# Two query tiles per values visit in the first attention, with a third buffer for transposed probabilities

## The chip, the cores and the metric

The kernel runs on one core of one Trainium2 chip. Its engines are TensorE (PE, with its weight loads shown apart as PEld), VectorE (DVE), ScalarE (ACT), GpSimd (POOL) and SyncE (SP), which here only issues DMAs. The metric is the device time of one execution in microseconds; the time given for a kernel is the median of its runs.

## The reference, cut to what matters

Four layers follow each other on x of 2 x 1024 tokens with 128 features: a causal attention with 16 heads of 64, a mixture of experts, a second attention with heads of 8, and a ternary feed-forward layer. Each one is normalised before and after, and added to x. The change lies in the first attention:

```python
q, k, v = (proj(wq), proj(wk), proj(wv))
scores = jnp.einsum('bhqd,bhkd->bhqk', q, k) * scale
scores = jnp.where(causal, scores, -jnp.inf)
probs = jax.nn.softmax(scores, axis=-1)
out = jnp.einsum('bhqk,bhkd->bhqd', probs, v)
...
x = x + _layernorm(_L0_attn_ref(_layernorm(x, axis=-1), ...), axis=-1)
```

## The kernel before, in words

The first attention (`attention(0)` on each engine) goes through 8 pairs of heads (c), and for each pair through the two batches (b, a "half" each) and the 8 query tiles of 128 queries. In the first half of a pair the tiles come in the order 0, 4, 1, 5, 2, 6, 3, 7, in the second one reversed: 7, 3, 6, 2, 5, 1, 4, 0. A group g is one query tile of one pair, an item i one of its two heads, so there are 128 groups and 256 items. A query tile qt has qt + 1 key tiles because of the causal mask.

What happens to an item:

- `scores(i)` on PE (L1256) writes one of the two score tiles pS; it waits until the maximum of item i - 2 has read that tile.
- `maximum(i)` on DVE (L983) adds the mask, finds the row maximum and puts the scores into one of three `probs` buffers.
- `exponential(i)` on ACT (L742) makes the probabilities, with the row sums beside them.
- The transposes on PE (L1295) turn the probabilities 128 x 128 at a time into PSUM, up to four tiles to a "round". Three PSUM banks pT serve all rounds in turn, the projections of the next head pair too (L1166, L1170), so round r waits for the copy of round r - 3.
- The copies into PT (L722 on ACT, L1025 on DVE) alternate between the engines by the number of the round; a projection's copy is ACT's (L670, L678).
- `values(k, g, i)` on PE (L1218) multiplies PT with V for both heads of the group, each head in its own 64 columns of the array, into columns 0 to 127 of the PSUM tile pO. `outputs(g)` on DVE (L942) copies that to attnT.

Every engine works in program order. The order on PE, per two groups, is: scores of two items, transposes of an older item, values of an older group, transposes of the next item; then the same again. On ACT the exponential of item i stands ahead of the copy of item i - 2; on DVE an output copy stands ahead of the maximum of its step. The copies into PT, which has two buffers, wait until the values of the group two earlier are done (the counter `o`). A visit of `values` waits for the output copy of the group before (the counter `n`) and for all copies up to two items back.

At the start of each half, `turn` (L1192) transposes the reciprocals of the row sums of the half before into columns 128 to 255 of pO, DVE copies them out (L891), SP writes them to DRAM and reads them back spread over partitions (`spread`, L435 and L442), and POOL multiplies the half's outputs with them (L629). After the last half the output projection (L1330, 256 matmuls) starts with the first batch and waits for POOL's last multiplication before the second batch. DVE normalises the result and POOL adds it to X (L559), the input x in SBUF, which is loaded at the kernel's start.

Of the kernel before, what the change touches and what calls it, by code (L numbers as in the profile page):

```python
# [23 lines left out]
P = 128  # L24
# [3 lines left out]
ST = S // P  # L28
# [5 lines left out]
HPC = P // DH0  # L34
# [12 lines left out]
TBANKS = 3  # L47
# [3 lines left out]
QUEUED = 4  # L51
# [143 lines left out]
def build(nc, x, w0, wo0, router_w, router_b, w1, b1, w2, b2, wl1, wo1, fast_bT, w_fc, w_proj, uT, v, gate,  # L195
          consts, rotary, out):
    with ExitStack() as ctx:
# [44 lines left out]
        rot = [at(96, "rot0", [P, 4, S]), at(16, "rot1", [P, 4, S])]  # L242
        PT1 = at(96, "PT1", [P, 2, HPG, S])
        parts0 = at(136, "parts0", [P, 2, PARTS, S], BF16)
        yn2 = at(132, "yn2", [P, 2, TPB, D])
# [12 lines left out]

        X = sb("X", [P, NT, D])
        xnT = sb("xnT", [P, T])  # L260
        stats = sb("stats", [P, 2, NT, 6])
# [56 lines left out]


        ld_x, ld_c = [sem(f"ld_x{j}") for j in range(NB)], sem("ld_c")  # L320
        ld_w0, ld_w = sem("ld_w0"), sem("ld_w")
# [68 lines left out]
        def _(sp):  # L390
# [72 lines left out]
            for c in range(CH0):  # L463
                halves(c, 1)
                if c > 0:
                    spread(2 * c - 1)
                if c + 1 < CH0:
                    sp.wait_ge(A[0]["t"], plan.projection(c, 1, 2, 1) + 1)
                    sp.dma_start(w0s[:, :, :], w0[c + 1, :, :, :]).then_inc(ld_w0, 16)
                spread(2 * c)  # L470
                if c + 1 < CH0:
                    halves(c + 1, 0)
            spread(B * CH0 - 1)

# [181 lines left out]
        def _(act):  # L656
# [43 lines left out]
            def attention(k):  # L700
                a, plan = A[k], L[k]
                PT = PT0 if k == 0 else PT1
                def rounds_out(i):
                    for r in plan.at_step[i]:
# [17 lines left out]
                        nc.scalar.copy(PT[:, g % 2, h, k0 * P:(k0 + nk) * P], pT[r % TBANKS][:, 0:nk * P])\  # L722
                            .then_inc(a["cp_act"], 1)
# [105 lines left out]
        def _(dve):  # L829
# [57 lines left out]
            def copy_turned(half):  # L887
                dve.wait_ge(turned, half + 1)
                if half >= 1:
                    dve.wait_ge(factors_out, 16 * half)  # L890
                nc.vector.tensor_copy(factorsT[:, :], pO[0:HPC * ST, P:2 * P]).then_inc(turned_copied, 1)  # L891

# [39 lines left out]
            def attention(k, put):  # L932
                a, plan = A[k], L[k]
                PT = PT0 if k == 0 else PT1
# [57 lines left out]
                for i in range(plan.n + QUEUED + 2):  # L992
# [23 lines left out]
                    for r in plan.at_step[i]:  # L1016
# [5 lines left out]
                        dve.wait_ge(a["t"], r + 1)  # L1022
                        if gg >= 2:
                            dve.wait_ge(a["o"], gg - 1)
                        nc.vector.tensor_copy(PT[:, gg % 2, hh, k0 * P:(k0 + nk) * P], pT[r % TBANKS][:, 0:nk * P])\  # L1025
                            .then_inc(a["cp_dve"], 1)
# [22 lines left out]
            nc.vector.tensor_scalar(half_down[:, :], wsc[:, :], -0.5, None, ALU.mult).then_inc(q_d, 1)  # L1049
            attention(0, lambda c, b, qt: attnT[:, b, c, qt * P:(qt + 1) * P])  # L1050
            copy_turned(CH0 * B - 1)
# [102 lines left out]
        def _(pe):  # L1154
# [33 lines left out]
            def turn(half):  # L1188
                pe.wait_ge(dens_inverted, half + 1)
                if half >= 1:  # L1190
                    pe.wait_ge(turned_copied, half)
                nc.tensor.transpose(pO[0:HPC * ST, P:2 * P], rden0[:, :, :].rearrange("p h t -> p (h t)"), ident)\  # L1192
                    .then_inc(turned, 1)

            def values(k, g, i):

                a, plan = A[k], L[k]
                w = P // plan.heads
                PT = PT0 if k == 0 else PT1
                c, b, qt = plan.order[g]  # L1200
                if g >= 1:
                    pe.wait_ge(a["n"], g)
# [8 lines left out]
                for kt in range(qt + 1):  # L1211
                    for h in range(plan.heads):
                        if k == 0:
                            v, rows = V0[:, b, kt, h * w:(h + 1) * w], slice(h * w, (h + 1) * w)
                        else:
                            head = c * HPG + h
                            v, rows = V1[:, b * ST + kt, head * DH1:(head + 1) * DH1], slice(h * w, h * w + DH1)
                        m = nc.tensor.matmul(pO[rows, 0:P], v, PT[:, g % 2, h, kt * P:(kt + 1) * P],  # L1218
                                             start=(kt == 0), stop=(kt == qt), skip_group_check=True)
                m.then_inc(a["o"], 1)  # L1220

            def attention(k):
# [42 lines left out]
                for i in range(plan.n + QUEUED + 1):  # L1265
# [228 lines left out]
```

## Time and profile before

| | us |
|---|---|
| median of 3 runs | 1220.84 |
| lowest and highest run | 1219.69, 1224.03 |
| span of the profiled execution | 1218.3 |
| first attention, about | 30 to 545 of the span |
| one pair of heads in it, from one `turn` to the next but one | 64.92 |

The profiled execution shows its span alone, from the first to the last instruction; it is 2.5 us below the median of the runs. A timeline row gives start, duration, engine, line, operation, tiles, shapes and how many instructions of that kind follow each other; a bracket tells how long the engine was idle before, and what ended that. Matmuls overlap, so the distance from one start to the next is what an instruction costs PE, and its own duration is longer. One multiplication of a values visit appears as two instructions, so a visit for 3 key tiles and 2 heads shows 12.

### The profile page before, as it was taken

How to read it: one execution, taken by the hardware profiler on the slowest of the kernel's cores; microseconds unless marked ns; L12 is line 12 of the kernel's file. 1: busy time of each engine (PE TensorE's matmuls, PEld its weight loads, DVE VectorE, ACT ScalarE, POOL GpSimd, SP SyncE). 2: the span in 40 equal slices, each digit the busy share in tenths (PEclk: the TensorE clock that was granted, in tenths of full speed). 3: DMA queues.
4: the chain of work that ended last, by engine and by line, in shares of the span. 5: the costliest groups of instructions: out<-in, count | busy, mean ns of one | idle time of the engine just before them, and what ended most of it. 6: DMA issues, size and time to landing. Idle time of an engine off the chain costs nothing.

```text
span 1218.3 us, 27937 instructions
## 1 busy us (share of the span) xinstructions
PE 1101.8 (90%) x10106; PEld 835.3 (69%) x10106; DVE 862.1 (71%) x2486; ACT 814.3 (67%) x1915; POOL 349.4 (29%) x345
## 2 busy tenths in 40 slices
PE   5999999999999999999899995988888888888866
PEld 3787878888878788889577663665556556556645
DVE  6655656565656565656423647999999999999964
ACT  3666676667666666750234443998889989989943
POOL 1884645546464545504000302010000000000033
PEclk8999999999999999999699996997999999999989
DMA  6222222222232232200111044022310202100001
GB/s 164 60 70 65 75 62 60 58 77 67 60 75 72 71 77 71 70 20 21 40 35 36 27 142 62 1 41 88 66 30 17 45 2 45 31 16 6 2 5 35
DMA packets 35322, 62.87 MB, mean 52 GB/s; under 512 B 4811, under 2 KB 18147, under 8 KB 35187
## 3 DMA queue, kind: packets, MB, share of 16 engines
q1 hardware_dynamic: 35186, 61.09, 20.7%
q8 instruction: 82, 1.34, 0.4%
q14 instruction: 54, 0.43, 0.1%
HBM read 27.39 MB, written 7.47 MB: 29 GB/s over the span
## 4 chain that ended last, share of the span: by engine, by line
PE 57%; DVE 18%; issue 11%; ACT 6%; POOL 5%; DMA 2%; SPq 1%; ACTq 0%; POOLq 0%; DVEq 0%
PE pT L1295 12%; PE pO L1218 12%; PE pS L1256 10%; DVE Zb L973 9%; PE pS L1362 5%; PE pT L1166 3%; ACT probs L742 3%; DVE Sm L988 3%; PE pT L1375 3%; PE pS L1330 2%; PE pT L1170 2%; ACT PT L722 1%; PE pS L1461 1%; DVE stats L833 1%; POOL Kl L609 1%
## 5 line engine op out<-in xcount | busy, mean ns | idle before, releaser
L1295 PE MATMUL pT<-cst,probs 128*128 128x128 f32 x2304 | 367.1, 286 | 53.7 <-ACT probs L742 50.5
L1295 PEld LDWEIGHTS pT<-cst,probs 128*128 128x128 f32 x2304 | 255.9, 142 | 148.5 <-ACT probs L742 100.1
L742 ACT ACTIVATE probs<-probs,nmax 128x128 f32<-128x128 f32 (+7 forms) x256 | 198.7, 776 | 130.5 <-DVE nmax L983 129.6
L722 ACT COPY PT<-pT 128x512 f32<-128x512 f32 (+3 forms) x576 | 263.8, 481 | 15.5 <-PE pT L1295 14.5
L983 DVE CUSTOM_DVE_ANT_0 probs<-pS,causal_wide 128x128 f32<-128x128 f32 (+7 forms) x256 | 192.2, 751 | 91.4 <-PE pS L1256 83.8
L1218 PE MATMUL pO<-PT,V 128*64 128x128 f32 (+1 forms) x4608 | 233.4, 281 | 1.9 <-DVE attnT L942 1.1
L742 ACT ACTIVATE probs<-Sm,nmax 128x128 f32<-128x128 f32 (+7 forms) x256 | 199.5, 779 | 51.3 <-DVE nmax L988 46.4
L1218 PEld LDWEIGHTS pO<-PT,V 128*64 128x64 f32 (+1 forms) x4608 | 181.2, 114 | 35.5 <-issue 20.1
L973 DVE TENSOR_SCALAR Zb<-pS 128x128 bf16<-128x128 f32 (+7 forms) x256 | 192.7, 753 | 12.8 <-PE pS L1262 12.4
L988 DVE CUSTOM_DVE_ANT_0 Sm<-pS,Zb 128x128 f32<-128x128 f32 (+7 forms) x256 | 193.4, 755 | 4.5
L566 POOL TENSOR_TENSOR rstd<-rstd,power 128x4 f32<-128x4 f32 x32 | 32.6, 1019 | 533.3 <-DVE rstd L840 533.3
L1025 DVE COPY PT<-pT 128x256 f32<-128x256 f32 (+3 forms) x192 | 100.0, 521 | 116.0 <-PE pT L1295 114.7
L1256 PE MATMUL pS<-Kh,Qs 128*128 128x512 f32 (+2 forms) x384 | 158.9, 423 | 5.9 <-DMA Kl<-Kl 5.9
L1256 PE MATMUL pS<-Kl,Qs 128*128 128x512 f32 (+2 forms) x384 | 128.8, 344 | 0.0
L1256 PE MATMUL pS<-KS,QS 72*128 72x512 bf16 (+3 forms) x384 | 108.3, 336 | 16.5 <-DVE nmax L988 8.5
L1256 PEld LDWEIGHTS pS<-Kh,Qs 128*128 128x128 f32 x384 | 73.3, 191 | 26.5 <-issue 20.4
L1256 PEld LDWEIGHTS pS<-Kl,Qs 128*128 128x128 f32 x384 | 73.5, 191 | 20.3 <-issue 14.6
L783 ACT ACTIVATE hT<-pS,b1s 128x512 f32<-128x512 f32 x64 | 43.8, 687 | 61.9 <-PE pS L1362 61.9
L609 POOL TENSOR_TENSOR Kl<-raw,Kh 64x512 fp32r<-64x512 f32 x60 | 76.5, 1275 | 4.8
L609 POOL TENSOR_TENSOR Ql<-raw,Qs 64x512 fp32r<-64x512 f32 x60 | 76.5, 1275 | 4.8
L1122 DVE SCALAR_TENSOR_TENSOR acc<-pT,router,acc 128x128 f32<-128x128 f32 x112 | 31.5, 345 | 63.0 <-PE pT L1375 63.0
L629 POOL TENSOR_TENSOR attnT<-attnT,wq_t 128x1024 f32<-128x1024 f32 x16 | 38.2, 2391 | 117.5 <-DMA wq_t<-factors 116.9
(189 smaller groups left out, 1337.9 us busy)
## 6 DMA issues: line engine op xcount, KB each, us to landing
wq_t<-factors SPq DMA_DIRECT2D x32, 256.0 KB, 4.0
Qs<-Ql SPq DMA_DIRECT2D x30, 256.0 KB, 3.8
Kh<-Kh SPq DMA_DIRECT2D x30, 256.0 KB, 3.6
Kl<-Kl SPq DMA_DIRECT2D x30, 256.0 KB, 4.6
split_q<-parts SPq DMA_DIRECT2D x18, 256.0 KB, 3.5
KS<-split_k SPq DMA_DIRECT2D x24, 192.0 KB
QS<-split_q SPq DMA_DIRECT2D x8, 512.0 KB
w1s<-in_w SPq DMA_DIRECT2D x16, 128.0 KB, 2.3
```

The lines of the kernel that those rows point to most:

```text
L609: i = pool.tensor_tensor(low[h], source[rows[h], :], high[h].bitcast(F32), ALU.subtract)
L722: nc.scalar.copy(PT[:, g % 2, h, k0 * P:(k0 + nk) * P], pT[r % TBANKS][:, 0:nk * P])\
L742: nc.scalar.activation(probs[:, i % NPROB, 0:n], src[:, 0:n], ACT.Exp, bias=nmax[:, i % 4:i % 4 + 1], scale=-1.0, accum_out=total).then_in ...
L783: nc.scalar.activation(hT[:, m % 2, f, j * BANK:(j + 1) * BANK], bank[u % 4 if m < E else u % 2], ACT.Gelu, bias=b1s[:, m % E, f:f + 1]).t ...
L973: nc.vector.tensor_scalar(Zb[:, i % NMASK, 0:n], pS[i % 2][:, 0:n], 0.0, MASKED, ALU.is_equal, ALU.mult).then_inc(a["z"], 1)
L983: nc.vector.tensor_tensor_reduce(probs[:, i % NPROB, 0:n], pS[i % 2][:, shift(k, qt):shift(k, qt) + n], causal_wide[:, S - n:S], -1.0, 3e3 ...
L988: nc.vector.tensor_tensor_reduce(Sm[:, i % NMASK, 0:n], pS[i % 2][:, 0:n], Zb[:, i % NMASK, 0:n], -(DH1 ** -0.5), 3e38, ALU.add, ALU.min, ...
L1025: nc.vector.tensor_copy(PT[:, gg % 2, hh, k0 * P:(k0 + nk) * P], pT[r % TBANKS][:, 0:nk * P])\
L1218: m = nc.tensor.matmul(pO[rows, 0:P], v, PT[:, g % 2, h, kt * P:(kt + 1) * P], start=(kt == 0), stop=(kt == qt), skip_group_check=True)
L1256: m = nc.tensor.matmul(pS[i % 2][:, (off + c0) * P:(off + c1) * P], lhs, keys[:, b if k == 0 else half % 2, h, c0 * P:c1 * P], start=(n == 0),
L1295: m = nc.tensor.transpose(pT[r % TBANKS][:, kt * P:(kt + 1) * P], probs[:, item % NPROB, (k0 + kt) * P:(k0 + kt + 1) * P], ident)
L1362: nc.tensor.matmul(bank[u % 4 if m < E else u % 2], w1s[:, m % 2, f * P:(f + 1) * P], xnT[:, j * BANK:(j + 1) * BANK], start=True, stop=Tr ...
```

## The change

In the first attention PE no longer visits `values` for an even group; at the visit of the odd group it does both, the even and the odd one, which are tiles t and t + 4 of the same pair and batch. They go to columns 0 to 127 and 128 to 255 of pO, and `turn` moves to columns 256 to 383. The wait for the output copy is made once per two groups. DVE copies both tiles with one instruction of 2 x 128 columns. The probabilities of a group now stay longer, so a third PT buffer is added, which lies in the memory of X; the copies wait for the group three earlier. X is therefore loaded from DRAM once more when all values are done (a wait on `o`, then one DMA of 1 MB), ahead of the last `spread` on SP, and POOL waits for it before the first addition. The second attention keeps its order.

```diff
+        PTs1 = [PT1[:, 0, :, :], PT1[:, 1, :, :]]
...
+        PTs0 = [PT0[:, 0, :, :], PT0[:, 1, :, :], X[:, :, :].rearrange("p (h t) d -> p h (t d)", h=HPC)]
...
+            sp.wait_ge(A[0]["o"], len(L[0].order))
+            sp.dma_start(X[:, :, :], x.rearrange("(n p) d -> p n d", p=P)).then_inc(ld_x_again, 16)
             spread(B * CH0 - 1)
...
+                        if k == 1:
+                            pool.wait_ge(ld_x_again, 16)
...
-                        if g >= 2:
-                            act.wait_ge(a["o"], g - 1)
+                        if g >= len(PT):
+                            act.wait_ge(a["o"], g - len(PT) + 1)
...
                     if k == 0:
+                        if g % 2 == 0:
+                            return
                         dve.wait_ge(a["o"], g + 1)
-                        if g % ST == 0 and g > 0:
+                        if g % ST == 1 and g > 1:
                             copy_turned(g // ST - 1)
-                        nc.vector.tensor_copy(put(*plan.order[g]), pO[:, 0:P]).then_inc(a["n"], 1)
+                        nc.vector.tensor_copy(put(*plan.order[g]),
+                                              pO[:, 0:2 * P].rearrange("p (a q) -> p a q", a=2)).then_inc(a["n"], 2)
...
-                if g >= 1:
+                at_col = qt // (ST // 2) * P if k == 0 else 0
+                if g >= 1 and (k == 1 or g % 2 == 0):
                     pe.wait_ge(a["n"], g)
...
                     if plan.ends_group(i - QUEUED):
-                        values(k, plan.group(i - QUEUED), i)
+                        g = plan.group(i - QUEUED)
+                        if k == 1:
+                            values(k, g, i)
+                        elif g % 2 == 1:
+                            values(k, g - 1, i)
+                            values(k, g, i)
```

PE, at the change from the first half of a pair to the second: the transposes of the two heads of tile 7 (eight key tiles, two rounds each) behind the first scores of the second half. First the kernel before; the bracket names the counters that a row waits for (a0_cp_act and a0_cp_dve are the copies, a0_p the exponentials).

```order
L1295 MATMUL pT<-cst,probs 128x128 [waits a0_cp_dve,a0_p]
L1295 MATMUL pT<-cst,probs 128x128 x3
L1295 MATMUL pT<-cst,probs 128x128 [waits a0_cp_act]
L1295 MATMUL pT<-cst,probs 128x128 x3
L1218 MATMUL pO<-PT_55,V_54 64x128 [waits a0_cp_dve,a0_cp_act,a0_n]
L1218 MATMUL pO<-PT_55,V_54 64x128 x7
L1295 MATMUL pT<-cst,probs 128x128 [waits a0_cp_dve,a0_p]
L1295 MATMUL pT<-cst,probs 128x128 x3
L1295 MATMUL pT<-cst,probs 128x128 [waits a0_cp_act]
L1295 MATMUL pT<-cst,probs 128x128 x3
L1166 MATMUL pT<-xnT,w0s 128x512 [waits ld_w0,a0_cp_dve]
```

The same place after the change:

```order
L1311 MATMUL pT<-cst,probs 128x128 [waits a0_cp_dve,a0_p]
L1311 MATMUL pT<-cst,probs 128x128 x3
L1311 MATMUL pT<-cst,probs 128x128 [waits a0_cp_act]
L1311 MATMUL pT<-cst,probs 128x128 x3
L1311 MATMUL pT<-cst,probs 128x128 [waits a0_cp_dve,a0_p]
L1311 MATMUL pT<-cst,probs 128x128 x3
L1311 MATMUL pT<-cst,probs 128x128 [waits a0_cp_act]
L1311 MATMUL pT<-cst,probs 128x128 x3
L1176 MATMUL pT<-xnT,w0s 128x512 [waits ld_w0,a0_cp_dve]
```

The values between the two items' transposes are gone, so four rounds of transposes and a projection stand in a row, and the fourth round waits for ACT's copies.

PE, in the second half of a pair: the transposes of the first head of tile 5 (six key tiles) and what stands behind them. First the kernel before.

```order
L1295 MATMUL pT<-cst,probs 128x128 [waits a0_cp_act,a0_p]
L1295 MATMUL pT<-cst,probs 128x128 x3
L1295 MATMUL pT<-cst,probs 128x128 [waits a0_cp_dve]
L1295 MATMUL pT<-cst,probs 128x128
L1218 MATMUL pO<-PT_55,V_54 64x128 [waits a0_cp_dve,a0_cp_act,a0_n]
L1218 MATMUL pO<-PT_55,V_54 64x128 x5
```

The same place after the change, where pO<-X reads the third PT buffer:

```order
L1311 MATMUL pT<-cst,probs 128x128 [waits a0_cp_act,a0_p]
L1311 MATMUL pT<-cst,probs 128x128 x3
L1311 MATMUL pT<-cst,probs 128x128 [waits a0_cp_dve]
L1311 MATMUL pT<-cst,probs 128x128
L1229 MATMUL pO<-X,V_54 64x128 [waits a0_cp_dve,a0_cp_act,a0_n]
L1229 MATMUL pO<-X,V_54 64x128 x13
L1229 MATMUL pO<-PT_55,V_54 64x128 [waits a0_cp_dve,a0_cp_act]
L1229 MATMUL pO<-PT_55,V_54 64x128 x5
```

The visit now has the values of tiles 6 and 2 one behind the other; before, those of tile 6 had been done ahead of the projection and the scores.

SP, at the end of the first attention, from the last spread but one, before:

```order
L435 DMA factors<-factorsT 16x128
L442 DMA wq_t<-factors 64x1024 x2
L435 DMA factors<-factorsT 16x128
L442 DMA wq_t<-factors 64x1024 x2
L476 DMA wo1s<-in_wo 128x128
```

The same place after the change:

```order
L438 DMA factors<-factorsT 16x128
L445 DMA wq_t<-factors 64x1024 x2
L477 DMA X<-in_x 128x16x128
L438 DMA factors<-factorsT 16x128
L445 DMA wq_t<-factors 64x1024 x2
L481 DMA wo1s<-in_wo 128x128
```

The load of X stands ahead of the last write and read of the factors.

## Rows read from the trace of the kernel before

**Rows 1.** Windows, one pair of heads; per engine busy us (instructions), then PEclk, DMA share, GB/s.

```profile
265.16:330.08 64.92, 64.80 (x580) 52.63 (x578) 39.56 (x110) 43.59 (x100) 34.92 (x35) 1.00 0.28 70
```

**Rows 2.** Timeline, PE: start us, us, engine, line, operation, out<-in, shapes, count.

```profile
309.52 0.93 PE L1295 MATMUL pT<-cst,probs 128*128 128x128 f32 x7
310.38 0.88 PE L1218 MATMUL pO<-PT,V 128*64 128x128 f32 x12
311.19 0.98 PE L1295 MATMUL pT<-cst,probs 128*128 128x128 f32 x7
311.93 0.48 PE L1256 MATMUL pS<-Kh,Qs 128*128 128x512 f32 x1
```

**Rows 3.** Timeline, weight loads of the same visit, idle before and releaser in brackets.

```profile
310.38 0.64 PEld L1218 LDWEIGHTS pO<-PT,V 128*64 128x64 f32 x12 [0.17 <-issue]
```

**Rows 4.** Groups by form, 30 to 541 us: busy, mean ns, idle before <-releaser.

```profile
L942 DVE COPY attnT<-pO 128x128 f32<-128x128 f32 x125 | 35.1, 281 | 0.0
...
L1025 DVE COPY PT<-pT 128x256 f32<-128x256 f32 x34 | 14.4, 425 | 15.5 <-PE pT L1295 15.5
```

**Rows 5.** Waits, 30 to 541 us: who waited for whom, total us, times, longest.

```profile
PEld pO L1218 <- ACT raw L670: 2.8, 8, 0.4
...
PEld pO L1218 <- DVE attnT L942: 1.4, 6, 0.2
```

**Rows 6.** Timeline, last pair of heads, where no projection lies between the transposes.

```profile
517.41 0.57 ACT L722 COPY PT<-pT 128x512 f32<-128x512 f32 x1
...
518.03 0.66 PE L1295 MATMUL pT<-cst,probs 128*128 128x128 f32 x4 [0.36 <-ACT PT L722]
```

**Rows 7.** Timeline, seven-tile transposes: exponential and first copy beside rows 2.

```profile
310.00 0.72 ACT L742 ACTIVATE probs<-probs,nmax 128x512 f32<-128x512 f32 x1 [0.45 <-DVE nmax L983]
...
310.71 0.56 ACT L722 COPY PT<-pT 128x512 f32<-128x512 f32 x1
```

**Rows 8.** Timeline, six tiles and eight tiles: transposes, and ACT's copy of their first round.

```profile
300.85 0.82 PE L1295 MATMUL pT<-cst,probs 128*128 128x128 f32 x6
...
301.92 0.57 ACT L722 COPY PT<-pT 128x512 f32<-128x512 f32 x1
...
318.42 1.04 PE L1295 MATMUL pT<-cst,probs 128*128 128x128 f32 x8
...
320.17 0.57 ACT L722 COPY PT<-pT 128x512 f32<-128x512 f32 x1
```

**Rows 9.** Timeline, reversed half: transposes, second exponential, projection's copy, values.

```profile
339.19 0.49 PE L1295 MATMUL pT<-cst,probs 128*128 128x128 f32 x3
...
340.99 0.94 ACT L742 ACTIVATE probs<-probs,nmax 128x768 f32<-128x768 f32 x1
...
341.29 0.55 PE L1295 MATMUL pT<-cst,probs 128*128 128x128 f32 x3
...
342.77 0.59 ACT L678 COPY V<-pT 128x512 f32<-128x512 f32 x1 [0.76 <-PE pT L1170]
...
343.80 0.88 PE L1218 MATMUL pO<-PT,V 128*64 128x128 f32 x12
```

**Rows 10.** Timeline, reversed half, last but one pair of tiles: transposes and second maximum.

```profile
347.39 0.38 PE L1295 MATMUL pT<-cst,probs 128*128 128x128 f32 x2
...
347.91 0.82 DVE L983 CUSTOM_DVE_ANT_0 probs<-pS,causal_wide 128x640 f32<-128x640 f32 x1
```

**Rows 11.** Timeline, end of the first attention: output projection, spread, rescaling, addition to X.

```profile
545.55 28.81 PE L1330 MATMUL pS<-wo0s,attnT 128*128 128x128 f32 x256
...
546.05 0.31 SPq L435 DMA_DIRECT2D factors<-factorsT  x1
...
552.04 2.35 POOL L629 TENSOR_TENSOR attnT<-attnT,wq_t 128x1024 f32<-128x1024 f32 x1 [16.42 <-DMA wq_t<-factors]
...
557.16 1.27 POOL L559 TENSOR_TENSOR X<-X,yn 128x512 f32<-128x512 f32 x1 [1.48 <-DVE yn L846]
```

**Rows 12.** DMA issues, 0 to 20 us: count, KB each, median us to landing.

```profile
X<-in_x SPq DMA_DIRECT2D x4, 256.0 KB, 4.1
```

More of the change, by code:

```diff
@@ L317, in build @@
                 pT[0][:, :], pT[1][:, :], pT[2][:, :], pO[:, :]]
+        ld_x_again = sem("ld_x_again")
         ld_x, ld_c = [sem(f"ld_x{j}") for j in range(NB)], sem("ld_c")
@@ L701, in attention @@
                 a, plan = A[k], L[k]
-                PT = PT0 if k == 0 else PT1
+                PT = PTs0 if k == 0 else PTs1
                 def rounds_out(i):
@@ L719, in rounds_out @@
                         h, g = plan.items[item][3], plan.group(item)
-                        if g >= 2:
-                            act.wait_ge(a["o"], g - 1)
-                        nc.scalar.copy(PT[:, g % 2, h, k0 * P:(k0 + nk) * P], pT[r % TBANKS][:, 0:nk * P])\
+                        if g >= len(PT):
+                            act.wait_ge(a["o"], g - len(PT) + 1)
+                        nc.scalar.copy(PT[g % len(PT)][:, h, k0 * P:(k0 + nk) * P], pT[r % TBANKS][:, 0:nk * P])\
                             .then_inc(a["cp_act"], 1)
@@ L890, in copy_turned @@
                     dve.wait_ge(factors_out, 16 * half)
-                nc.vector.tensor_copy(factorsT[:, :], pO[0:HPC * ST, P:2 * P]).then_inc(turned_copied, 1)
+                nc.vector.tensor_copy(factorsT[:, :], pO[0:HPC * ST, 2 * P:3 * P]).then_inc(turned_copied, 1)
             def second_norm(what, j):
@@ L933, in attention @@
                 a, plan = A[k], L[k]
-                PT = PT0 if k == 0 else PT1
+                PT = PTs0 if k == 0 else PTs1
                 def outputs(g):
                     if k == 0:
+                        if g % 2 == 0:
+                            return
                         dve.wait_ge(a["o"], g + 1)
-                        if g % ST == 0 and g > 0:
+                        if g % ST == 1 and g > 1:
                             copy_turned(g // ST - 1)
-                        nc.vector.tensor_copy(put(*plan.order[g]), pO[:, 0:P]).then_inc(a["n"], 1)
+                        nc.vector.tensor_copy(put(*plan.order[g]),
+                                              pO[:, 0:2 * P].rearrange("p (a q) -> p a q", a=2)).then_inc(a["n"], 2)
                     else:
@@ L1022, in attention @@
                         dve.wait_ge(a["t"], r + 1)
-                        if gg >= 2:
-                            dve.wait_ge(a["o"], gg - 1)
-                        nc.vector.tensor_copy(PT[:, gg % 2, hh, k0 * P:(k0 + nk) * P], pT[r % TBANKS][:, 0:nk * P])\
+                        if gg >= len(PT):
+                            dve.wait_ge(a["o"], gg - len(PT) + 1)
+                        nc.vector.tensor_copy(PT[gg % len(PT)][:, hh, k0 * P:(k0 + nk) * P], pT[r % TBANKS][:, 0:nk * P])\
                             .then_inc(a["cp_dve"], 1)
@@ L1049, in _ @@
             nc.vector.tensor_scalar(half_down[:, :], wsc[:, :], -0.5, None, ALU.mult).then_inc(q_d, 1)
-            attention(0, lambda c, b, qt: attnT[:, b, c, qt * P:(qt + 1) * P])
+            attention(0, lambda c, b, qt: attnT[:, b, c, :].rearrange("p (a t q) -> p t a q", a=2, t=ST // 2)[:, qt % (ST // 2), :, :])
             copy_turned(CH0 * B - 1)
@@ L1191, in turn @@
                     pe.wait_ge(turned_copied, half)
-                nc.tensor.transpose(pO[0:HPC * ST, P:2 * P], rden0[:, :, :].rearrange("p h t -> p (h t)"), ident)\
+                nc.tensor.transpose(pO[0:HPC * ST, 2 * P:3 * P], rden0[:, :, :].rearrange("p h t -> p (h t)"), ident)\
                     .then_inc(turned, 1)
@@ L1198, in values @@
                 w = P // plan.heads
-                PT = PT0 if k == 0 else PT1
+                PT = PTs0 if k == 0 else PTs1
                 c, b, qt = plan.order[g]
-                if g >= 1:
+                at_col = qt // (ST // 2) * P if k == 0 else 0
+                if g >= 1 and (k == 1 or g % 2 == 0):
                     pe.wait_ge(a["n"], g)
@@ L1217, in values @@
                             v, rows = V1[:, b * ST + kt, head * DH1:(head + 1) * DH1], slice(h * w, h * w + DH1)
-                        m = nc.tensor.matmul(pO[rows, 0:P], v, PT[:, g % 2, h, kt * P:(kt + 1) * P],
+                        m = nc.tensor.matmul(pO[rows, at_col:at_col + P], v, PT[g % len(PT)][:, h, kt * P:(kt + 1) * P],
                                              start=(kt == 0), stop=(kt == qt), skip_group_check=True)
```

## The prediction, made before the run

> **What bounds the kernel now.** I read the windows first, then the timeline of TensorE (PE) in the first attention, then the lists of waits and the rows of ACT beside it. One pair of heads takes 64.92 us, and PE is busy in 64.80 of them at its full granted clock of 1.00 (2.4 GHz), while DVE has 39.56 and ACT 43.59 [rows 1]. So from 30 to 545 us PE is one gapless chain, and eight times 64.92 is 519 us. Each thing that leaves this chain is gained in full, and each wait that enters it is paid in full. The waits it has now are small: the values visits wait 2.8 us in total for ACT's copies of projections and 1.4 us for output copies [rows 5].
>
> Why ACT and DVE never hold PE up is the important part. Between the two transposes of a pair of items stands a values visit. While PE multiplies there, ACT and DVE do the maximum, the exponential and the copies that PE needs next. The change takes every second one of these visits away and puts its work into the next visit, twice as long.
>
> **What it removes.** A visit has a price beside its multiplications. Seven transposes followed by the scores take 311.93 - 311.19 = 0.74 us, or 0.106 us each. The same seven followed by values take 310.38 - 309.52 = 0.86 us, so going in costs 0.12 us [rows 2]. The visit lasts 311.19 - 310.38 = 0.81 us [rows 2], its twelve weight loads 0.64 us [rows 3], so coming out costs 0.17 us. Together 0.29 us; 64 of 128 visits go, which gives 64 x 0.29 = 18.6 us. All of it is on the path. The row of the weight loads shows the cause: the loader stands idle for 0.17 us with nothing that it waits for, where the width of the weights changes from 128 to 64 columns [rows 3]. The Trainium skill, TensorEngine Tiling (Array Packing), section Key Properties, says that a change of the tiling mode drains the engine, though a change of the tile within a mode doesn't. By that rule the second half of a joint visit is free of the price; the row agrees for the way in, and no row here has two groups in one visit.
>
> DVE has 64 copies of 256 columns instead of 128 of 128 columns: 128 x 0.281 - 64 x 0.425 = 8.8 us less, with the price of 256 columns taken from the PT copies [rows 4]. DVE isn't the bound, so I count nothing for it. If PE came to wait for DVE everywhere, it would be worth up to those 8.8 us. The output copy's wait of PE, 1.4 us, mostly goes [rows 5].
>
> **What it adds: waits behind ACT, in the half without values.** Three PSUM banks serve the transposes, so round r waits for the copy of round r - 3. Two items with five or more key tiles have two rounds each; with no values between them four rounds stand in a row, and the fourth needs the copy of the first. By the order this copy is ACT's, and on ACT it stands behind the next exponential, which stands behind a maximum and the scores. That this wait is real, the kernel before shows at one place, in the last pair, which has no projection to fill PE's time: PE starts a round at 518.03, and ACT's copy ends at 517.41 + 0.57 = 517.98 [rows 6].
>
> I set the new order against the rows, since the scores, maximum, exponential and first copy keep their places:
>
> - Seven key tiles: the first transposes start at 309.52 [rows 2], so without the values the fourth round would be due after 7 + 4 transposes, at 309.52 + 11 x 0.106 = 310.69. The exponential runs from 310.00, the copy from 310.71 to 311.27 [rows 7]. PE waits 0.6 us.
> - Six: due at 300.85 + 10 x 0.106 = 301.91, copy done at 302.49 [rows 8]. Again 0.6 us.
> - Eight: due at 318.42 + 12 x 0.106 = 319.69, copy done at 320.74 [rows 8]. 1.05 us.
> - Five: I take 0.6 us as in the two beside it, bounded by 0 and 1.05.
> - Reversed half, the values of tiles 6 and 2 together: PE now goes from 339.19 + 3 x 0.106 = 339.51 straight to what started at 341.29. From there to the values were 343.80 - 341.29 = 2.51 us, so it arrives at 342.02. The visit needs the projection's copy, which ACT can only begin after the exponential from 340.99 to 341.93 and which takes 0.59 us [rows 9]; 342.52 plus the signal. 0.55 us.
> - Reversed half, tiles 4 and 0: after four transposes from 347.39, at 347.81, and one head's scores of about 0.3 us (an estimate), the next scores need the maximum that ends at 347.91 + 0.82 = 348.73 [rows 10]. 0.6 us.
> - The first two blocks of the reversed half come out near zero; I put 0.3 us for both, bounded by 0 and 1.
>
> Sum: 0.6 + 0.6 + 1.05 + 0.6 + 0.55 + 0.6 + 0.3 = 4.3 us per pair of heads, and 8 x 4.3 = 34.4 us. The doubled visit can't pay any of it back: ACT and DVE get ahead and then idle there, because there are only two score tiles, but PE has no idle time to give up.
>
> The waits of today (4.2 us [rows 5]) may vanish into these. On the other side the restart after a wait isn't free; I put it at 0 to 0.1 us for some 64 waits. I let the two cancel.
>
> **The third buffer and the load of X.** The buffer itself costs no instruction and its wait for the values three groups back is always long past. X's 1 MB goes out when the values end, ahead of the last write and read of the factors. The output projection runs from 545.55 for 28.81 us and needs the second batch after half of it, at 559.96; the last factors are written at 546.05, and POOL's multiplication ends at 552.04 + 2.35 = 554.39 [rows 11]. So 5.6 us of delay are hidden. The four loads of X at the kernel's start, 1 MB in all, land 4.1 us after their issue in the median [rows 12]. If the factors wait behind X for that long, nothing is late; if the 1 MB goes through as four such loads one after another, 16.4 us, PE waits 10.8 us. I take the former, since the four at the start were on the way together. POOL's first addition to X starts at 557.16 [rows 11], some 12 us after the load's issue; this wait is covered unless the load takes three times the 4.1 us. The wait also stands on SP ahead of the last spread alone, and everything else there is past.
>
> **Sum.** 34.4 - 18.6 = +15.8 us, rounded to +15. The profiled execution would have a span of 1218.3 + 15 = 1233 us; the median of the runs stands 2.5 us above the span, so I predict 1236 us. Low end of the terms: no wait in the reversed half and none at five tiles, 2.25 x 8 = 18 us, less 18.6 and 4.2, or 1216. High end: 5.5 us per pair (the five-tile wait at 1.05, 1 us more in the reversed half), 44 us, less 18.6, and 5 us for restarts: 1251.
>
> **The rivals.**
>
> 1. The waits shrink to about half, because ACT's queue moves forward with the missing visits (ACT has 21 us free per pair [rows 1]). For it: an exponential may start sooner where it waited for other work. Against it: at seven tiles the bracket shows the exponential already waiting for the maximum, not for ACT's queue [rows 7]. It gives 17.2 - 18.6, about 1220: no change.
> 2. Faster: the waits don't come at all and only the switches count. The mechanism would be that ACT's first copy is done before PE's fourth round; it decides in the forward half, from the point where the chain of scores, maximum, exponential and copy is 0.6 us shorter than the rows have it. It gives 1220.8 - 18.6 = 1202. Rows 6 speak against it. The Trainium skill's rule on the drain, by itself, gives this time. The same page, section PSUM Bottleneck, warns that copies out of PSUM may become the bound when TensorE gets faster, and the round at 518.03 agrees with that.
> 3. Slower still, by a load of X that holds up the last factors: 10.8 us more, 1247.
> 4. The change doesn't do what it says: each group's values still pay the switch, since each waits for the copies' counters anew. Then 18.6 us of gain are missing, 1255.
>
> **How the numbers follow.** My forecast 0.60, rival 1 0.13, rival 2 0.13, rival 3 0.08, rival 4 0.06. The range from 1216 to 1250 takes in the forecast with its terms, rivals 1 and 3; it leaves out rivals 2 and 4. A measurement of this kernel can tell about 0.5%, 6 us, from no change. Faster by more: rival 2, 0.13. Within: rival 1 and the low edge of the forecast, 0.15. Slower: the rest, 0.72.
>
> **What would show it.** Right: the first attention lasts some 15 us longer; PE has 64 fewer gaps before values; the list of waits has transposes waiting for ACT's PT copies with some 25 us, eight of them near 1 us, where it had next to none, and values waiting for a projection's copy, near 0.5 us each; a pair of heads takes about 66.9 us. Wrong: a pair of heads at or under 64.9 us; or PE waiting in the output projection for POOL; or a gap of 0.17 us between the two groups of one visit.

## The result, and the profile after

| | before | after |
|---|---|---|
| median of the runs | 1220.26 us (1219.29 to 1224.03) | 1245.95 us (1243.69 to 1247.16) |
| ratio to before | | 1.0198, 95% interval 1.0171 to 1.0224 |
| profiled execution, span | 1218.3 us | 1245.4 us |
| one pair of heads | 64.92 us | 67.15 us |
| last turn of the first attention (the start of its TensorE step) | 545.43 us | 564.11 us |
| from there to the transposes of the fourth normalised block | 38.22 us | 41.39 us |

The change makes the kernel about 2% slower (1.7 to 2.2%); 1236 us was predicted. Here is the page after, the span and the engines' totals (busy us, share, instructions):

```profile
span 1245.4 us, 27926 instructions
...
PE 1101.2 (88%) x10106; PEld 842.2 (68%) x10106; DVE 854.5 (69%) x2422; ACT 811.8 (65%) x1915; POOL 349.3 (28%) x345
```

PE does the same 10106 instructions in nearly the same busy time, but its share falls from 90% to 88%: on balance the added time is idle time. The window of one pair of heads says so too; beside [rows 1] it is 2.2 us longer while PE is busy 1.1 us less:

```profile
282.80:349.95 67.15, 63.73 (x579) 52.68 (x577) 38.45 (x99) 43.11 (x100) 34.66 (x35) 1.00 0.28 67
```

The list of waits from 30 to 575 us (who waited for whom, total us, times, longest) answers to [rows 5]:

```profile
PEld pO L1229 <- issue: 14.7, 57, 0.7
PEld pT L1311 <- ACT PT L729: 16.3, 22, 1.1
...
PEld pS L1267 <- DVE nmax L993: 10.4, 27, 0.8
PEld pT L1311 <- ACT X L729: 9.4, 12, 1.1
...
PEld pO L1229 <- ACT raw L677: 3.5, 7, 0.5
```

In the kernel before, the same list had, beside [rows 5]:

```profile
PEld pO L1218 <- issue: 19.6, 112, 0.2
PEld pT L1295 <- ACT PT L722: 2.4, 10, 0.6
```

"PT" and "X" are the PT buffers' two places, so the transposes (L1311) wait 25.7 us for ACT's copies; 25 us had been predicted as a sign, and the terms of its sum make 8 x 2.85 = 22.8. The visits with idle time ahead of them and nothing named that they wait for ("issue") fall from 112 to 57, of 128 and 64 visits in all. The timeline of the weight loads of one pair shows where the loader now waits (idle before and releaser in brackets):

```profile
285.58 1.54 PEld L1229 LDWEIGHTS pO<-PT,V 128*64 128x64 f32 x28 [0.71 <-issue]
292.14 0.19 PEld L1267 LDWEIGHTS pS<-Kh,Qs 128*128 128x128 f32 x1 [0.61 <-DVE nmax L993]
297.00 0.19 PEld L1267 LDWEIGHTS pS<-Kh,Qs 128*128 128x128 f32 x1 [0.24 <-DVE nmax L993]
300.87 0.19 PEld L1267 LDWEIGHTS pS<-Kh,Qs 128*128 128x128 f32 x1 [0.24 <-issue]
303.33 0.14 PEld L1311 LDWEIGHTS pT<-cst,probs 128*128 128x128 f32 x1 [0.64 <-ACT X L729]
311.16 0.20 PEld L1311 LDWEIGHTS pT<-cst,probs 128*128 128x128 f32 x2 [0.67 <-ACT PT L729]
320.29 0.31 PEld L1311 LDWEIGHTS pT<-cst,probs 128*128 128x128 f32 x3 [0.68 <-ACT PT L729]
330.11 0.42 PEld L1311 LDWEIGHTS pT<-cst,probs 128*128 128x128 f32 x4 [1.14 <-ACT X L729]
342.08 0.19 PEld L1267 LDWEIGHTS pS<-Kh,Qs 128*128 128x128 f32 x1 [0.32 <-DVE nmax L993]
343.73 2.60 PEld L1229 LDWEIGHTS pO<-PT,V 128*64 128x64 f32 x48 [0.44 <-ACT raw L677]
```

ACT's timeline has, just ahead of the first of these rows:

```profile
284.94 0.57 ACT L685 COPY V<-pT 128x512 f32<-128x512 f32 x1
```

The rounds at 303, 311, 320 and 330 us are the fourth ones at five, six, seven and eight key tiles. Three other rows need care:

- At 285.58 stand the values of tiles 6 and 2. The list names no releaser, but ACT's copy of a projection ends at 284.94 + 0.57 = 285.51, and in each of the seven places like this one such a copy ends 0.07 us before the load. So this is the wait for a projection's copy. The way into a visit has 0.17 us of the 0.71 anyway [rows 3]; 0.54 us are new.
- At 297.00 the 0.24 us are no new wait, although the maximum is named: behind a projection the loader idles 0.24 us also where it waits for nothing, as at 300.87. Of the 27 places where scores wait for the maximum 16 have these 0.24 us. They make 3.8 of the 10.4 us, so 6.6 are new.
- At 343.73 the values stand behind the turn. There the kernel before waited too, 2.8 us in 8 places [rows 5], against 3.5 us in 7 now; 0.7 us are new, 0.1 of them here.

Together this pair has 0.64 + 0.67 + 0.68 + 1.14 + 0.54 + 0.61 + 0.32 + 0.1 = 4.7 us of new waits, where the prediction had 4.3.

The PE timeline of one joint visit, with the transposes behind it:

```profile
333.64 1.09 PE L1229 MATMUL pO<-PT,V 128*64 128x128 f32 x16
334.56 1.92 PE L1229 MATMUL pO<-X,V 128*64 128x128 f32 x32
336.41 1.09 PE L1311 MATMUL pT<-cst,probs 128*128 128x128 f32 x8
```

From the first group's start to the second's it is 0.92 us for 16 instructions, 0.057 us each; the second group takes 1.85 us for 32, 0.058 us each, coming out included. In the loads there is no idle time at this place either. So nothing is lost between the groups.

Last the end of the first attention, beside [rows 11]: the issues (SPq), POOL, and the transposes of the fourth normalised block (L1361).

```profile
563.61 0.82 SPq L477 DMA_DIRECT2D X<-in_x  x1
...
564.22 28.81 PE L1346 MATMUL pS<-wo0s,attnT 128*128 128x128 f32 x256
...
564.73 1.84 SPq L438 DMA_DIRECT2D factors<-factorsT  x1
570.39 1.14 SPq L445 DMA_DIRECT2D wq_t<-factors  x2
...
575.03 2.35 POOL L636 TENSOR_TENSOR attnT<-attnT,wq_t 128x1024 f32<-128x1024 f32 x1 [17.03 <-DMA wq_t<-factors]
577.35 1.04 POOL L573 TENSOR_TENSOR rstd<-rstd,power 128x4 f32<-128x4 f32 x1
578.42 1.37 DVE L853 TENSOR_SCALAR yn<-pS,mv,rstd 128x128 f32<-128x128 f32 x4 [5.18 <-POOL rstd L573]
...
605.50 1.12 PE L1361 MATMUL pO<-cst,xn 128*128 128x128 f32 x4 [4.07 <-DVE xn L853]
```

The output projection runs through in 28.81 us as before. But the write of the factors, issued behind X, is followed by their read only 5.66 us later (1.40 us before: 546.05 and 547.45), so POOL's multiplication ends 13.27 us behind the last turn instead of 8.96. The first power for the normalisation (L573) stands behind it on POOL, and DVE then waits for that power for 5.18 us.

### The profile page after: what moved, and what is told of

It reads as the page before. It is cut to its first block, busy times and chain, and to the rows that moved or that the text cites. A ratio compares the mean times of both kernels' runs of the same rounds, so it can differ in the third digit from the quotient of the medians.

```text
span 1245.4 us, 27926 instructions
## 1 busy us (share of the span) xinstructions
PE 1101.2 (88%) x10106; PEld 842.2 (68%) x10106; DVE 854.5 (69%) x2422; ACT 811.8 (65%) x1915; POOL 349.3 (28%) x345
## 4 chain that ended last, share of the span: by engine, by line
PE 52%; DVE 20%; issue 16%; ACT 7%; DMA 2%; POOL 1%; SPq 1%; DVEq 0%; ACTq 0%; POOLq 0%
PE pO L1229 13%; PE pT L1311 10%; DVE Zb L983 9%; PE pS L1267 9%; PE pS L1378 4%; PE pT L1176 4%; ACT probs L749 3%; DVE Sm L998 3%; PE pT L1391 3%; PE pT L1180 2%; ACT PT L729 2%; DVE probs L993 1%; PE pS L1477 1%; DVE stats L840 1%; DMA KS<-split_k 1%
## 5 line engine op out<-in xcount | busy, mean ns | idle before, releaser
L1311 PE MATMUL pT<-cst,probs 128*128 128x128 f32 x2304 | 362.4, 286 | 73.0 <-ACT probs L749 50.2
L1311 PEld LDWEIGHTS pT<-cst,probs 128*128 128x128 f32 x2304 | 256.5, 143 | 165.3 <-ACT probs L749 92.1
L729 ACT COPY PT<-pT 128x512 f32<-128x512 f32 (+3 forms) x512 | 231.2, 478 | 43.1 <-PE pT L1311 41.8
L573 POOL TENSOR_TENSOR rstd<-rstd,power 128x4 f32<-128x4 f32 x32 | 32.6, 1019 | 537.5 <-DVE rstd L847 537.5
L1229 PE MATMUL pO<-PT,V 128*8 128x128 f32 (+1 forms) x3832 | 174.9, 279 | 3.8 <-issue 2.5
L1229 PEld LDWEIGHTS pO<-PT,V 128*8 128x8 f32 (+1 forms) x3832 | 140.9, 109 | 22.0 <-issue 10.5
L1035 DVE COPY PT<-pT 128x512 f32<-128x512 f32 (+3 forms) x128 | 66.5, 520 | 89.5 <-PE pT L1311 88.3
```

The lines of the kernel that those rows point to most:

```text
L729: nc.scalar.copy(PT[g % len(PT)][:, h, k0 * P:(k0 + nk) * P], pT[r % TBANKS][:, 0:nk * P])\
L1035: nc.vector.tensor_copy(PT[gg % len(PT)][:, hh, k0 * P:(k0 + nk) * P], pT[r % TBANKS][:, 0:nk * P])\
L1229: m = nc.tensor.matmul(pO[rows, at_col:at_col + P], v, PT[g % len(PT)][:, h, kt * P:(kt + 1) * P], start=(kt == 0), stop=(kt == qt), skip_ ...
L1311: m = nc.tensor.transpose(pT[r % TBANKS][:, kt * P:(kt + 1) * P], probs[:, item % NPROB, (k0 + kt) * P:(k0 + kt + 1) * P], ident)
```

## The experiments

Theory 1 is the prediction's: what the joint visits save in switches, waits behind ACT take back, because four rounds of transposes now stand in a row. Rivals: the joint visit is dear by itself; DVE's copies decide; the load of X decides. Each run is given as its median, its ratio to the kernel before on the same chip, and the ratio's 95% interval.

**Loading X earlier.** The load waits for two groups fewer, which have long read the third buffer by then:

```diff
-            sp.wait_ge(A[0]["o"], len(L[0].order))
+            sp.wait_ge(A[0]["o"], len(L[0].order) - 2)
```

> The changed kernel with one edit: the load of X waits for 126 groups of values in place of 128; the last two groups don't read the third buffer. Theory 1 (the 1 MB delays the last factors, and POOL's late multiplication holds up the normalisation behind it): POOL's last multiplication ends about 9 us after the last turn as before the change, not 13.3 us; the fourth block of transposes of the normalised x starts about 38 us after it, not 41.4 us; the time falls by about 3 us from 1246, to 1243. Rival (the 8 us that the attention doesn't explain are all shifts of the clock in later stages): that distance stays at 41.4 us or the time stays at 1246.

1241.35 us, 1.0169 (1.0134 to 1.0204). The last turn stays (564.3 us), POOL's multiplication ends 10.94 us behind it instead of 13.27, and the fourth block's transposes stand at 39.2 us instead of 41.39. X was still on its way when the factors' write was issued (560.15 and 564.92 us; X lands 6.5 us after its issue), so the effect is smaller than a full undoing. The time fell by 4.6 us, more than these 2.2; the account below has the rest.

**ACT copies ahead of the exponential**, in the half of the items that lost its values:

```diff
-                    if k == 0:
+                    if k == 0 and i % (2 * HPC) < HPC:
+                        rounds_out(i)
+                        exponential(i)
+                    elif k == 0:
                         exponential(i)
                         rounds_out(i)
```

> The changed kernel with one edit on ACT: in the two steps of each four that have no values visit, the copy of an older item's transposes stands ahead of the exponential, not behind it. Theory 1 (PE waits because the copy that frees a PSUM bank stands behind the exponential on ACT): the waits of transposes for ACT's copies fall from 25.7 us to under 8 us, a pair of heads takes 64 to 65 us instead of 67.2, and the time falls by 18 to 25 us, to 1221 to 1228. Rival (PE waits because without values between them maximum and exponential themselves come too late): the waits only change their name, to transposes waiting for exponentials and scores for maxima, and the time stays within 5 us of 1246.

1225.06 us, 1.0022 (0.9999 to 1.0045): 20.9 us come back from an edit that moves nothing but ACT's order. The waits from 30 to 575 us in this kernel:

```profile
PEld pS L1270 <- DVE nmax L996: 10.0, 22, 1.1
PEld pT L1314 <- ACT PT L729: 3.4, 11, 0.4
PEld pO L1232 <- ACT raw L677: 2.8, 1, 2.8
PEld pT L1314 <- ACT X L729: 1.6, 5, 0.4
```

The transposes' 25.7 us have become 5.0. The place with eight key tiles, where the fourth round had waited 1.14 us, now has all its rounds in one row of the timeline, with ACT's copy of the first round ahead of the next exponential:

```profile
317.06 1.93 PE L1314 MATMUL pT<-cst,probs 128*128 128x128 f32 x16
317.70 0.59 ACT L729 COPY X<-pT 128x512 f32<-128x512 f32 x1 [2.44 <-PE pT L1314]
...
318.18 1.15 ACT L749 ACTIVATE probs<-probs,nmax 128x1024 f32<-128x1024 f32 x1
```

One pair of heads takes 63.86 us, 1.06 below the kernel before: with the waits for copies gone, part of the switches' gain shows. The scores' wait for the maximum, 10.0 us in the list, is untouched and is a part of what is still missing.

**The visits apart again**, with the copies together: the first group's values ahead of the step's transposes, the second's behind them.

```diff
-                            values(k, g, i)
+                            late = (g, i)
 ...
+                    if late:
+                        values(k, *late)
```

> The changed kernel with one edit on PE: the two groups are still done in the same step, but the transposes of the next item stand between them, so that PE changes to the values and back twice, as often as before the change. What PE waits for ahead of the first group stays as it is. Theory 1 (a change of the weights' width costs 0.29 us in and out together, and the joint visit saves 64 of them): 14 to 18.6 us longer than the changed kernel, about 1262. Rival (the joint visit still pays, since each group waits for the copies' counters anew): no change from 1246.

1263.64 us, 1.0341 (1.0307 to 1.0375): 17.7 us more than the changed kernel. The window of one pair, where PE is busy 2.5 us more than with the change and the pair is 2.5 us longer:

```profile
282.80:352.49 69.69, 66.25 (x580) 52.66 (x578) 38.79 (x101) 42.91 (x102) 34.93 (x34) 1.00 0.27 65
```

Eight added visits in 2.5 us make 0.32 us each, where the prediction read 0.29. This is the whole price of a visit at this place, where many of the added ones stand right behind a projection. The list of waits puts the loader's idle time ahead of 21 of those, 0.76 us each, down to ACT's copies; but the same 0.76 us stand ahead of 8 more with nothing to wait for, and PE isn't idle there, so these rows don't show a wait for ACT. That the waits stay when the visits come apart in this way (16.9 and 9.4 us behind ACT for the transposes) shows that the position between the two items of the first group counts, not the number of visits.

**X loaded again in the kernel before**, at the place the change gives it:

```diff
+            sp.wait_ge(A[0]["o"], len(L[0].order))
+            sp.dma_start(X[:, :, :], x.rearrange("(n p) d -> p n d", p=P)).then_inc(ld_x_again, 16)
             spread(B * CH0 - 1)
 ...
+                        if k == 1:
+                            pool.wait_ge(ld_x_again, 16)
```

> The kernel before with one part of the change: X is loaded again ahead of the last spread, when all values are done, and POOL waits for it before its first addition. Theory 1: the attention keeps 64.92 us per pair of heads; POOL's last multiplication ends about 13 us after the last turn in place of 9 us, and the normalisation behind it makes the kernel 3 to 4 us longer: about 1224. Rival (TensorE hides the delay, as the prediction had it, and the later stages' extra time is the clock's): 1220.

1226.58 us, 1.0040 (1.0019 to 1.0062). The pair stays at 64.93 us, the last turn at 545.48. The end, SP's issues and POOL:

```profile
545.18 0.83 SPq L475 DMA_DIRECT2D X<-in_x  x1
546.10 1.97 SPq L436 DMA_DIRECT2D factors<-factorsT  x1
551.76 1.14 SPq L443 DMA_DIRECT2D wq_t<-factors  x2
...
556.68 2.35 POOL L634 TENSOR_TENSOR attnT<-attnT,wq_t 128x1024 f32<-128x1024 f32 x1 [20.81 <-DMA wq_t<-factors]
558.99 1.04 POOL L571 TENSOR_TENSOR rstd<-rstd,power 128x4 f32<-128x4 f32 x1
```

The load alone, without any change of the attention, makes the same pattern; the fourth block's transposes come 41.64 us after the last turn.

**X behind the factors, in the changed kernel.** Nothing but the order on SP:

```diff
+            spread(B * CH0 - 1)
             sp.wait_ge(A[0]["o"], len(L[0].order))
             sp.dma_start(X[:, :, :], x.rearrange("(n p) d -> p n d", p=P)).then_inc(ld_x_again, 16)
-            spread(B * CH0 - 1)
```

> The changed kernel with X loaded behind the last write and read of the factors, where nothing reads the factors after it. Theory 1, that the load costs 3.2 us by keeping POOL's rescale from starting: the last turn stays at 564.1 us, POOL's multiplication ends 9.0 us after it (13.27 with the change), and the normalised blocks' transposes stand 28.8, 31.5 and 38.2 us behind it as before; 18.7 us over the kernel before, 3.2 less than the changed kernel. Rival, that POOL then waits for X in its first addition: the transposes stay at 34.7 and 41.4 us, and the time stays at the changed kernel's.

1243.29 us, 1.0176 (1.0162 to 1.0190). The end of this kernel:

```profile
564.08 0.31 SPq L438 DMA_DIRECT2D factors<-factorsT  x1
565.47 1.08 SPq L445 DMA_DIRECT2D wq_t<-factors  x2
567.01 0.82 SPq L478 DMA_DIRECT2D X<-in_x  x1
570.05 2.36 POOL L636 TENSOR_TENSOR attnT<-attnT,wq_t 128x1024 f32<-128x1024 f32 x1 [12.88 <-DMA wq_t<-factors]
...
575.19 1.27 POOL L566 TENSOR_TENSOR X<-X,yn 128x512 f32<-128x512 f32 x1 [1.48 <-DVE yn L853]
```

POOL's multiplication ends 8.95 us behind the last turn and the normalised blocks' transposes stand at 28.76, 31.54 and 38.22 us, as before the change. POOL's first addition to X waits for DVE, not for X. The time is 21.5 us over the kernel before, 3.3 less than the changed kernel's 24.8 beside it (next run but one); both stand higher than the 18.7 and 21.9 that were expected. So neither the 1 MB nor its wait is dear, but its place ahead of an 8 KB write.

**Two copies of 128 columns** of one joint visit's outputs, in place of one of 256:

```diff
-                        nc.vector.tensor_copy(put(*plan.order[g]),
-                                              pO[:, 0:2 * P].rearrange("p (a q) -> p a q", a=2)).then_inc(a["n"], 2)
+                        for t in range(2):
+                            nc.vector.tensor_copy(put(*plan.order[g])[:, t, :], pO[:, t * P:(t + 1) * P]).then_inc(a["n"], 1)
```

> The changed kernel with DVE copying the two tiles with two instructions of 128 columns in place of one of 256 (the joint copying undone alone). Theory 1 (DVE is off the path, its 8.8 us are worth nothing): DVE busy 8 to 9 us longer, the time within 3 us of 1246. Rival (PE, which now waits for maxima too, waits for DVE in general): up to 8 us longer, 1254.

1243.69 us, 1.0180 (1.0154 to 1.0205): no difference from the changed kernel that can be told, with the pair at 67.16 us. DVE's busy time on the page rises by 4.3 us (854.5 to 858.8), about half of what was expected, since two copies in a row overlap: 128 of them cover 30.6 us, not 128 x 0.279 = 35.7. DVE's saving is worth nothing.

**The changed kernel once more**, unaltered:

> The changed kernel itself, unaltered, timed in more rounds. Theory 1, that the change costs 18.7 us up to the last turn and 3.2 us in the normalisation and nothing behind that: 21.9 us over the kernel before, a ratio near 1.018, and whatever differs behind the last transposes of the normalised X comes with a shift of the granted clock. Rival: the change also costs some 4 us in the later stages, for instance through X at another place in time: 25.7 us over the kernel before, a ratio of 1.021.

1245.88 us, 1.0203 (1.0186 to 1.0219), so 24.8 us more than before: nearer to the rival's number than to 21.9. See the account below.

**Putting together what helped.** Copies first with X early; the kernel before with nothing but copies first; and copies first with X behind the factors:

> The changed kernel with both edits: copies ahead of the exponential in the two steps without values, and the load of X after 126 groups. Theory 1 (two separate causes, which add): a pair of heads takes 63.9 us, the last turn comes near 543 us, the fourth block of transposes of the normalised x about 39.2 us after it, and the time is 3 to 4 us below that of the copies alone, 1221 to 1222. Rival (the load, if it comes earlier, disturbs the attention's end or gains nothing): 1225.

> The kernel before, with only the new order on ACT in the same two steps of each four. It tells apart whether that order helps by itself or only where no values stand between the transposes. Theory 1 (before the change the values hide ACT's copies): little, 0 to 3 us less than 1222, a pair of heads 64.5 to 64.9 us. Rival (the order on ACT is better in any case): a pair of heads near 63 us and 10 us or more off the time.

> Copies first as above, and the load of X behind the last spread in place of ahead of it. Theory 1 (it is the order on the queue by which the 1 MB delays the factors): POOL's last multiplication ends 9 us after the last turn as before the change; X lands just about when POOL wants to add to it, so the fourth block of transposes comes 38.2 to 39.5 us after the last turn; the time is 1221. Rival (X's own arrival is what POOL waits for): the addition moves and the distance stays near 41 us, the time at 1225.

They took 1219.63 us (0.9987, 0.9970 to 1.0003), 1216.99 us (0.9973, 0.9953 to 0.9992) and 1218.96 us (0.9979, 0.9959 to 0.9999). The best versions of both kernels are equal within their intervals, some 2 to 4 us below the kernel before. A pair of heads takes 64.57 us in the second and 63.85 in the third. So the new order on ACT is worth 0.35 us per pair in the kernel before (64.92 to 64.57) and 3.3 us in the changed one (67.15 to 63.86), where the change had taken the values away. What the third gains per pair over the second it loses at the start: its first turn comes at 71.62 us instead of 68.91, and the 68.40 us from there to the next turn but one, instead of 65.97, hold 2.30 us of PE's idle time ahead of values that wait for a projection's copy. The kernel before had 2.4 us of transposes waiting for ACT's copies; with the copies first 0.4 remain.

**An account.** If the shift of the last turn and the shift of the fourth normalised block behind it are all that an edit does, their sum should be the difference of the times (the ratio less one, times the median of before):

| run | last turn | normalisation | sum | measured |
|---|---|---|---|---|
| the change | +18.7 | +3.2 | +21.9 | +24.2 |
| the change once more | +18.3 | +3.3 | +21.6 | +24.8 |
| X early | +18.9 | +1.0 | +19.9 | +20.6 |
| X behind the factors | +18.0 | 0.0 | +18.0 | +21.5 |
| two copies | +18.8 | +3.0 | +21.8 | +22.0 |
| visits apart | +37.8 | +3.0 | +40.8 | +41.7 |
| copies first | -2.6 | +3.6 | +1.0 | +2.7 |
| before, X again | +0.1 | +3.4 | +3.5 | +4.9 |
| copies first, X early | -2.7 | +0.8 | -1.9 | -1.6 |
| before, copies first | -3.0 | 0.0 | -3.0 | -3.3 |
| copies first, X behind | -2.2 | 0.0 | -2.2 | -2.6 |

The sums carry every row to within 2.3 us but the second and the fourth, where 3.2 and 3.5 us are left; there the sums lie 1 to 2 us below the intervals. Where they lie in the profiled runs, the windows from the fourth block's transposes to the end show, of before, then of the change, then of the kernel before with copies first, which has the later code of before, and last of the changed kernel with X early, which has the later code of the change:

```profile
583.65:1218.30 634.65, 542.56 (x5182) 377.33 (x5182) 507.97 (x1447) 458.00 (x1103) 45.97 (x36) 0.94 0.16 37
```

```profile
605.50:1245.40 639.90, 548.15 (x5182) 380.24 (x5182) 508.12 (x1447) 458.70 (x1103) 45.99 (x36) 0.93 0.16 37
```

```profile
580.70:1220.40 639.70, 547.33 (x5182) 379.63 (x5182) 508.21 (x1447) 458.84 (x1103) 46.03 (x36) 0.93 0.16 37
```

```profile
603.50:1238.40 634.90, 541.60 (x5182) 376.78 (x5182) 508.11 (x1447) 458.33 (x1103) 46.03 (x36) 0.94 0.16 37
```

The same 5182 instructions of PE, with a granted clock of 0.93 instead of 0.94, are busy some 5 us longer, and the stretch is 5 us longer. The third kernel does so too and is none the slower by its median; the fourth takes no longer than before. So this goes with the clock and varies between executions. The kernel before shows it without any change: 29 of its executions, on one chip, run from 1216.40 us at a mean granted clock of 0.969 to 1227.56 us at 0.957. The rows of the account fit that. The second and fourth, with 3.2 and 3.5 us left over, had median clocks of 0.960 and 0.963 beside 0.967 for the kernel before; X early and the two copies, with 0.7 and 0.2 left over, had 0.9635 beside 0.964 and 0.965. All nine executions of the changed kernel itself lie between 0.958 and 0.963, the nine of the kernel before beside the second measurement between 0.963 and 0.967. Whether the change brings the lower clock about stays open.

## Why the prediction was right or wrong

**The waits, right in place and somewhat small.** The fourth rounds of transposes wait as worked out, each a little longer: 0.64, 0.67, 0.68 and 1.14 us for the predicted 0.6, 0.6, 0.6 and 1.05. In the reversed half the values of tiles 6 and 2 wait 0.54 for 0.55, and the scores at tiles 4 and 0 wait 0.61 for 0.6; the "0.3 us for both" of the first two blocks is 0.42 in the pair shown. Over all pairs the lists have 25.7 us of waits at the transposes, and new ones of 6.6 at the scores, 0.7 at the values behind the turn and 7 x 0.54 = 3.8 at the values of tiles 6 and 2: 36.8 instead of 34.4 us. What was mis-sized is the fourth rounds, 25.7 us for the 22.8 of the sum; the rest is 11.1 for 11.6.

**The switches, right.** The visits are free of a second price, as the joint visit's rows show, and taking them apart costs 0.32 us for each. The Trainium skill, TensorEngine Tiling (Array Packing), section Key Properties, has a change of mode drain the engine and a change of the tile within a mode not; the 0.92 us for 16 instructions followed by 1.85 for 32 agree. By -18.6 for the switches and +36.8 for the new waits the last turn would come 18.2 us later; it comes 18.7 us later. The old waits did not vanish as the prediction let them: the 2.8 us for projections' copies are still there, and only the 1.4 us for output copies went in the main, with 2.4 us of the transposes that the prediction hadn't counted. That restarts and the switches' exact price, 0.29 or 0.32 us, make up for the difference isn't shown by itself. Of the 3.7 us that the last turn missed +15 by, 2.4 are waits, 0.8 is the rounding of +15.8, and 0.5 stay open.

**The load of X, wrong.** The step "If the factors wait behind X for that long, nothing is late" weighed the delay against PE's second batch alone, and "the wait also stands on SP ahead of the last spread alone, and everything else there is past" looked at SP's queue but not at POOL's. The delay's size was right: the factors' read came some 4.3 us later where 4.1 had been taken, within the 5.6 us that PE had to spare, and PE waited for nothing. X itself landed 6.5 us after its issue, not 4.1. But POOL works in program order: its multiplication stands ahead of the first power and the first addition of the normalisation, so 4.3 us later there is 3.2 us later in the transposes that start the next stage. The runs with X ahead of the factors in the kernel before (+3.4 in the normalisation) and behind them in the changed one (0.0) show it. The prediction's sign to watch for, PE waiting in the output projection for POOL, didn't appear, and the cost came nonetheless.

**DVE's copies, right**: their saving is real (the output copies of the first attention cover 26.5 us; 127 of the 128 before cover 35.6) and worth nothing.

**The total.** 1236 us was predicted and 1246 measured. Of the 10 us missing, 3.7 are the last turn, 3.2 the normalisation; the remaining 3 lie in the later stages and go with the granted clock, as far as single profiles can tell. That the time lies within the range to 1250 is in part luck: the upper end was made of larger waits in the first attention, restarts and rival 3, PE waiting for the factors, while 6 of the 10 missing us came behind the first attention, 3.2 from the load by way of POOL and 3 from stages that the prediction left as they were.

**The rivals.** Waits at half, at no waits, or a switch for each group: none came. That ACT's order and not ACT's load causes the waits, the run with the copies first shows: rival 2's condition, the first copy done before the fourth round, was met there by order, and a pair then took 63.86 us. The full 1202 us of rival 2 didn't follow: by the list the scores then still wait 10.0 us for the maximum and the transposes 5.0 us for copies, and the load of X costs 3.6 us in the normalisation.

## What to carry to other kernels

A piece of work that costs PE a switch may also be the cover under which ACT and DVE do what PE needs next; before it is merged away, write down for each place that loses it when PE arrives and when the buffer is free. Where such a wait appears, first try the order on the engine that is waited for: a copy that frees a bank goes ahead of the next exponential, here 20.9 us for one swapped pair of lines. When a transfer is put ahead of a small one, follow the small one's reader into its own engine's queue: what stands behind it there pays, even if the first consumer has time to spare.

## What the runs showed of the hardware

- An 8 KB write issued 1.1 us behind a 1 MB load on the same queue let its reader issue 5.66 us later, instead of 1.40 without the load. By the list of DMA issues the load lands 6.5 us after its issue (6.3 in the kernel before with the load), the write behind it after 5.6 us in both, and after 1.3 us without the load. Up to the fourth normalised block the load cost nothing by itself, as the run with X last shows, and 3.2 us as a neighbour.
- Two copies of 128 columns in a row on DVE cover 0.48 us (30.6 us for 64 pairs), one of 256 columns 0.414.
- Behind the fourth block's transposes the same later code took 634.65 us (before) and 639.70 us (before with copies first) at granted clocks of 0.94 and 0.93, and 634.90 us (X early) and 643.19 us (the change once more) at 0.94 and 0.93. A difference of 4 us in a single profile of this kernel proves nothing.
